# Transposes of a macaron block moved from TensorE to VectorE squares of 32 with stores and loads through DRAM

## The chip, the cores and the metric

The kernel runs on one core of one Trainium2 chip. The metric is the device time of one execution in microseconds (us). Engines: TensorE (PE; PEld is its weight load), VectorE (DVE), ScalarE (ACT), GpSimd (POOL) and SyncE (SP), which issues all DMAs of this kernel.

## The reference

A macaron block on 4096 rows of 128 channels (4 batches of 1024): half of a mixture-of-experts feed-forward, linear attention with 32 heads of 4 channels, and the feed-forward again, each on the layer-normalised rows and added back.

```python
def _L0_ffn_ref(hidden_states, router_w, bias, gate_w, up_w, down_w, sh_gate_w, sh_up_w, sh_down_w):
    topk_idx, tw = _route(x, router_w, bias)            # 4 of 16 experts, out of 2 of 4 groups
    combine = (jax.nn.one_hot(topk_idx, E, dtype=tw.dtype) * tw[..., None]).sum(1)
    h = jnp.einsum('td,edf->etf', x, gate_w)
    u = jnp.einsum('td,edf->etf', x, up_w)
    y = jnp.einsum('etf,efd->etd', jax.nn.silu(h) * u, down_w)
    routed = jnp.einsum('etd,te->td', y, combine)
    sh = jax.nn.silu(x @ sh_gate_w) * (x @ sh_up_w) @ sh_down_w
    return (routed + sh).reshape(hidden_states.shape)
...
x = x + 0.5 * _L0_ffn_ref(_layernorm(x, axis=-1), ...)
x = x + _L0_attn_ref(_layernorm(x, axis=-1), ...)       # a = q k^T, ctx = a v, group norm, out projection
x = x + 0.5 * _L0_ffn_ref(_layernorm(x, axis=-1), ...)
```

## The kernel before

The rows stay in SBUF as X, rows on the partitions. The feed-forward runs in 16 steps t of 512 rows (8 blocks, twice: steps 0 to 7 and 8 to 15), two steps to a pair p. A step has 18 units w: 2 shared experts and 16 routed ones, all computed for all rows. A unit u is, on TensorE, the gate product into `gateP[u % 2]`, the up product into `upP[u % 2]`, and the down product of the unit four before (`LAG`), which adds up in `yP`. Each product is three matmuls of 128x512 in split precision (high and low halves of the weights and of the activations, lines 449, 450 and 453). ScalarE turns the gate with SiLU (843), VectorE multiplies it with the expert's combine weight out of `CB` (T, 1160) and with the up product (A, 1191), ScalarE rounds A to its high half (817) and GpSimd subtracts to get the low half (340). Attention of one batch goes along in each of pairs 2 to 5 (steps 4 to 11), spread over the pair's units.

Each engine has its program written out in order, by units: what stands at `w == 12` is issued there, and semaphores order the engines. TensorE waits before the gate product of unit u for VectorE's T of unit u-2 and before its up product for A of unit u-2, since the banks are two.

The products contract over the channels, so they want the rows with channels on the partitions. Three things are therefore transposed in a step, by TensorE against an identity matrix, into PSUM:

- rows: at w = 17 the normalised rows `XN` of step t+2 become `prepP` (`transpose_next`, 482), and ScalarE copies them to `XT` at the next w = 0 (`next_full`, 746); the high and low halves and the router's logits (490) come from XT at w = 1 and 2;
- outputs: at w = 4 ScalarE copies `yP` of the step before to `YT` (730), at w = 12 TensorE transposes it into `backP` (`transpose_back`, 471), and at w = 13 VectorE adds half of it to X (`residual`, 1078);
- combine weights: the routing (VectorE, w = 2 to 9) leaves them in `comb`; at w = 12 TensorE transposes (`transpose_weights`, 498), ScalarE copies to `CT` (761), and SyncE stores them to DRAM (`combT`, 291) and loads them back, each row spread over all partitions, as eight `CB` tiles of 512 KB (299), each as soon as the experts of the running step are done with its place.

SyncE's queue after the first loads is, for each step: wait for CT, store, wait for the store, eight loads of CB; in steps 8 and on, then the output store of the step before. The row statistics of step t+2 are taken by VectorE at w = 11 and 12 (941, 906 to 915), the reciprocal root by GpSimd at w = 14 (351, 354), the rows normalised by ScalarE at w = 15 and 16 (736).

Of the kernel before, what the change touches and what calls it, by code (L numbers as in the profile page):

```python
# [28 lines left out]
F32 = mybir.dt.float32  # L29
# [19 lines left out]
def macaron_kernel(nc, x, Wqkv_w, Wqkv_b, gn_w, gn_b, out_w, out_b, router_w, bias,  # L49
# [20 lines left out]
    IDENT_AT = 4  # L70
    ATT_OPS = 18
# [8 lines left out]
    with ctx:  # L80
# [23 lines left out]
        YT = sb("YT", [P, BLOCK])  # L104

# [23 lines left out]
        CT = sb("CT", [E * TILES, P])  # L129
# [68 lines left out]

        x_first, x_rest = sem("x_first"), sem("x_rest")
# [10 lines left out]
        y_copied, y_back, x_updated = sem("y_copied"), sem("y_back"), sem("x_updated")  # L210
# [42 lines left out]
        def combine_bank(t):  # L253

            return (upP[0], attP)[t] if isinstance(t, int) and t < 2 else prepP

        @block.sync
        def _(sp):
# [29 lines left out]
            def spread_weights(t, first):  # L288

                sp.wait_ge(ct_ready, t + 1)  # L290
                sp.dma_start(combT[bass.ds(t, 1)].rearrange("o e (j p) -> (o e j) p", p=P),
                             CT[:, :]).then_inc(ct_stored, 16)
                sp.wait_ge(ct_stored, 16 * (t + 1))
                for g in range(SPREAD // CSEM if first else 0, E // CSEM):
                    if not first:

                        sp.wait_ge(gate_weighted, E * (t - 1) + (g + 1) * CSEM)
                    src = combT[bass.ds(t, 1), g * CSEM:(g + 1) * CSEM, :]
                    sp.dma_start(CB[:, g * CSEM:(g + 1) * CSEM, :],
                                 src.broadcast_to([P, CSEM, BLOCK])).then_inc(cb_in[g], 16)  # L300

            def store(t):

                sp.wait_ge(x_updated, t + 1)
                blk = t - NBLK
                dst = out_v[bass.ds(blk // 2, 1), bass.ds(blk % 2, 1)]
                sp.dma_start(dst.rearrange("b h p j d -> (b h p) j d"),
                             X[:, bass.ds(blk * TILES, TILES), :]).then_inc(stored, 16)

            spread_weights(0, True)  # L310
# [18 lines left out]
        def _(pool):  # L329
# [25 lines left out]

# [35 lines left out]
            def pair(p, first, attention, last):  # L391
                n = PAIR * p
                for u in range(PAIR):
# [6 lines left out]
                    if w == 14 and not last:  # L400
                        step_rstd(2 * p + s + 2)
                    if w == 2 and not early and not (last and s == 1):
                        next_low(2 * p + s + 1, (s + 1) % 2)
# [42 lines left out]
        def _(pe):  # L446
# [21 lines left out]
            def transpose_back(t):  # L468
                pe.wait_ge(y_copied, t + 1)
                for j in range(TILES):  # L470
                    mm = pe.transpose(backP[:, j * P:(j + 1) * P], YT[:, j * P:(j + 1) * P], ident[:, :])  # L471
                mm.then_inc(y_back, 1)

            def transpose_next(t):
                pe.wait_ge(xn_ready, 2 * (t + 1))
                if isinstance(t, int) and t == 1:

                    pe.wait_ge(gate_weighted, 2)
                elif not (isinstance(t, int) and t in (0, 2)):
                    pe.wait_ge(ct_ready, t)  # L480
                for j in range(TILES):
                    mm = pe.transpose(prepP[:, j * P:(j + 1) * P], XN[:, j, :], ident[:, :])  # L482
                mm.then_inc(xt_done, 1)

            def logits(t):

                pe.wait_ge(xt_ready, t + 1)
                bank = backP if isinstance(t, int) and t < 2 else prepP
                for j in range(TILES):
                    mm = pe.matmul(bank[:, j * E:(j + 1) * E], XT[:, j * P:(j + 1) * P], RT[:, :],  # L490
                                   start=True, stop=True)
                mm.then_inc(logits_done, 1)

            def transpose_weights(t):
                pe.wait_ge(route_seq, ROUTE_OPS * (t + 1))
                if isinstance(t, int) and t == 0:
                    pe.wait_ge(mul_done, 1)
                pe.transpose(combine_bank(t)[:, 0:P], comb[:, :], ident[:, :]).then_inc(ct_done, 1)

            def attention_stage(u, b):  # L500
# [9 lines left out]
                if u in (9, 14):  # L510

                    g = (u - 9) // 5
                    if g == 0:

                        pe.wait_ge(attended, 2 * (b + 1))
                        pe.wait_ge(x_updated, 2 * (b + ATT0) - 1)
                    else:

                        pe.wait_ge(x_updated, 2 * (b + ATT0))
# [33 lines left out]
                if u == 33:  # L553
                    pe.wait_ge(att_act, ATT_ACT * b + 11)
                    for g, bank in enumerate((attP, backP)):
                        if g == 0:

                            pe.wait_ge(att_seq, v + 18)
                        else:

                            pe.wait_ge(x_updated, 2 * (b + ATT0) + 1)
# [66 lines left out]
            def pair(p, first, attention, last, after=False):  # L628
# [3 lines left out]
                for u in range(6 if first else 0, PAIR + (LAG if last else 0)):  # L632
# [28 lines left out]
                    if w == 12 and not (first and s == 0):  # L661
                        if attention:

                            pe.wait_ge(att_act, ATT_ACT * (p - ATT0) + (5 if s else 2))
                        if s == 0 and after:

                            pe.wait_ge(attended, 2 * (p - ATT0 + 1))
                        transpose_back(t0 + s - 1)
# [32 lines left out]
            for p in range(ATT0, ATT1):  # L701
                pair(p, False, True, False, True)
            for p in range(ATT1, LAST):
                pair(p, False, False, False, p == ATT1)
# [9 lines left out]
        def _(act):  # L714
# [8 lines left out]
            def copy_y(t):  # L723
                act.wait_ge(down_done, UNITS * (t + 1))
                if isinstance(t, int) and t == STEPS - 1:
                    for h in range(2):
# [3 lines left out]
                act.copy(YT[:, :], yP[:, :]).then_inc(y_copied, 1)  # L730

            def normalise(t, blk, part):

                act.wait_ge(rstd_ready, 2 * (t + 1))
                for j in range(part * TILES // 2, (part + 1) * TILES // 2):
# [20 lines left out]
            def copy_weights(t):  # L756
# [4 lines left out]
                act.copy(CT[:, :], combine_bank(t)[0:E * TILES, 0:P]).then_inc(ct_ready, 1)  # L761
# [61 lines left out]
            def pair(p, first, attention, last):  # L823
                n, t0 = PAIR * p, 2 * p
                for u in range(PAIR + (LAG + 1 if last else 0)):
# [39 lines left out]
                    if not (last and s >= 1):  # L865
                        if w == (6 if early else 0):
                            next_full(t0 + s + 1)
# [4 lines left out]
                        if w == (17 if early else 13):  # L872
                            copy_weights(t0 + s + 1)
                    if w in (15, 16) and not last:
                        normalise(t0 + s + 2, 2 * ((p + 1) % BATCH) + s, w - 15)
# [25 lines left out]
        def _(dve):  # L901
# [173 lines left out]
            def residual(t, blk):  # L1075
                dve.wait_ge(y_back, t + 1)
                xb = X[:, bass.ds(blk * TILES, TILES), :].rearrange("p j d -> p (j d)")
                dve.scalar_tensor_tensor(xb, backP[:, :], 0.5, xb, ALU.mult,
                                         ALU.add).then_inc(x_updated, 1)
# [83 lines left out]
            def pair(p, first, attention, last):  # L1163
                n, t0 = PAIR * p, 2 * p
                for u in range(PAIR):
# [27 lines left out]
                    if w == 13 and not (first and s == 0):  # L1193
                        residual(t0 + s - 1, 2 * ((p - 1 + s) % BATCH) + (1 - s))
# [9 lines left out]
                    if w == (12 if early else 11) and not last:  # L1204
# [7 lines left out]
                    if w == (13 if early else 12) and not last:  # L1212
# [105 lines left out]
```

## Time and profile before

| | us |
|---|---|
| median of 3 runs | 665.72 (665.72 to 665.89) |
| the profiled execution | 665.98 |
| its span | 664.2 |
| PE busy | 658.0 (99%) |
| DVE, ACT, POOL busy | 519.2 (78%), 406.4 (61%), 445.1 (67%) |
| DMA queue, share of 16 engines | 31.9% |

The clock that TensorE was granted is full in all 40 slices of the span. The time between the profiled execution's span and its own time is 1.8 us. Busy shares are means over 16 steps; what an edit is worth is read from the place where it stands, in the timeline.

### The profile page before, as it was taken

Reading aid. Unit: us, or ns where it says so; the run is one execution under the profiler, and the core shown is the slowest. Engines: PE = TensorE matmul, PEld = TensorE weight load, DVE = VectorE, ACT = ScalarE, POOL = GpSimd, SP = SyncE. Lnnn points to the kernel's source line nnn. Section 1 sums busy time; section 2 is a strip of 40 time slices with the busy share of each in tenths; the row PEclk is TensorE's granted clock in tenths of the full one; section 3 lists DMA queues with packets and bytes.
Section 4 is the critical chain, followed back from the end, with each engine's and each line's share of the span. In section 5 each row is a group of like instructions: output and inputs, shape, how many; then the busy total and the mean of one; then the engine's idle time right before and its main releaser. Section 6 shows DMA issues by size and latency. Waiting matters only on the chain.

```text
span 664.2 us, 10555 instructions
## 1 busy us (share of the span) xinstructions
PE 658.0 (99%) x3169; PEld 550.7 (83%) x3169; DVE 519.2 (78%) x1441; ACT 406.4 (61%) x817; POOL 445.1 (67%) x385
## 2 busy tenths in 40 slices
PE   8999999999999999999999999999999999999997
PEld 7888888888888888888888888888888888888886
DVE  6896969698785977869778788787785968868664
ACT  5876575656666566666567655676566565655554
POOL 6997666666756678565775667766667666666663
PEclk9999999999999999999999999999999999999999
DMA  9816060603307033070240700604207042250700
GB/s 232 276 51 256 5 252 1 242 14 109 148 0 256 1 120 136 1 255 1 88 168 1 245 12 22 249 1 175 97 20 254 0 162 111 60 212 3 270 0 33
DMA packets 30262, 75.38 MB, mean 113 GB/s; under 512 B 3569, under 2 KB 12545, under 8 KB 30209
## 3 DMA queue, kind: packets, MB, share of 16 engines
q1 hardware_dynamic: 30208, 74.74, 31.9%
q8 instruction: 25, 0.41, 0.2%
q14 instruction: 29, 0.23, 0.1%
HBM read 72.11 MB, written 2.62 MB: 113 GB/s over the span
## 4 chain that ended last, share of the span: by engine, by line
PE 98%; DVE 1%; issue 0%; ACT 0%; POOL 0%; DVEq 0%; POOLq 0%
PE gateP L449 10%; PE yP L453 10%; PE yP L449 10%; PE yP L450 10%; PE upP L449 10%; PE gateP L453 10%; PE upP L453 10%; PE gateP L450 10%; PE upP L450 10%; PE prepP L490 2%; PE attP L507 1%; PE prepP L482 1%; PE backP L471 1%; PE yP L578 1%; PE backP L563 1%; PE attP L563 1%
## 5 line engine op out<-in xcount | busy, mean ns | idle before, releaser
L340 POOL TENSOR_TENSOR A_lo<-A,A_hi 128x512 fp32r<-128x512 f32 x287 | 370.1, 1291 | 203.4 <-ACT A_hi L817 203.4
L843 ACT ACTIVATE gateP<-gateP 128x512 f32<-128x512 f32 x252 | 146.6, 582 | 201.9 <-PE gateP L453 201.0
L1160 DVE TENSOR_TENSOR T<-gateP,CB 128x512 f32<-128x512 f32 x252 | 173.2, 687 | 88.5 <-ACT gateP L843 80.7
L817 ACT CAST A_hi<-A 128x512 fp32r<-128x512 f32 x287 | 176.0, 613 | 11.3 <-DVE A L1191 7.8
L1191 DVE TENSOR_TENSOR A<-upP,T 128x512 f32<-128x512 f32 x254 | 175.6, 691 | 8.7
L449 PE MATMUL gateP<-XT_hi,W_hi 128*128 128x512 f32 x288 | 118.6, 412 | 0.0
L449 PE MATMUL yP<-A_hi,W_hi 128*128 128x512 f32 x288 | 112.6, 391 | 0.0
L453 PE MATMUL yP<-A_lo,W_hi 128*128 128x512 f32 x288 | 112.5, 391 | 0.0
L453 PE MATMUL gateP<-XT_lo,W_hi 128*128 128x512 f32 x288 | 112.5, 391 | 0.0
L450 PE MATMUL gateP<-XT_hi,W_lo 128*128 128x512 f32 x288 | 112.3, 390 | 0.0
L450 PE MATMUL yP<-A_hi,W_lo 128*128 128x512 f32 x288 | 112.1, 389 | 0.0
L449 PE MATMUL upP<-XT_hi,W_hi 128*128 128x512 f32 (+1 forms) x286 | 111.5, 390 | 0.0
L453 PE MATMUL upP<-XT_lo,W_hi 128*128 128x512 f32 (+1 forms) x286 | 111.4, 389 | 0.0
L450 PE MATMUL upP<-XT_hi,W_lo 128*128 128x512 f32 (+1 forms) x286 | 111.1, 389 | 0.0
L453 PEld LDWEIGHTS gateP<-XT_lo,W_hi 128*128 128x128 f32 x288 | 54.0, 188 | 11.7
L453 PEld LDWEIGHTS yP<-A_lo,W_hi 128*128 128x128 f32 x288 | 54.1, 188 | 11.6
L449 PEld LDWEIGHTS yP<-A_hi,W_hi 128*128 128x128 f32 x288 | 54.1, 188 | 11.4 <-POOL A_lo L340 0.2
L450 PEld LDWEIGHTS yP<-A_hi,W_lo 128*128 128x128 f32 x288 | 54.1, 188 | 11.3
L450 PEld LDWEIGHTS upP<-XT_hi,W_lo 128*128 128x128 f32 x286 | 53.7, 188 | 11.5
L453 PEld LDWEIGHTS upP<-XT_lo,W_hi 128*128 128x128 f32 x286 | 53.7, 188 | 11.5
L449 PEld LDWEIGHTS upP<-XT_hi,W_hi 128*128 128x128 f32 x286 | 53.7, 188 | 11.5
L449 PEld LDWEIGHTS gateP<-XT_hi,W_hi 128*128 128x128 f32 x288 | 54.3, 189 | 8.8 <-POOL W_lo L333 0.3
(231 smaller groups left out, 645.2 us busy)
## 6 DMA issues: line engine op xcount, KB each, us to landing
CB<-combT SPq DMA_DIRECT2D x126, 512.0 KB, 6.9
out_dram<-X SPq DMA_DIRECT2D x7, 256.0 KB, 2.0
X<-in_L_attn_x_dram SPq DMA_DIRECT2D x3, 512.0 KB, 9.4
W_in<-in_L_ffn_gate_w_dram SPq DMA_DIRECT2D x4, 256.0 KB, 5.1
W_in<-in_L_ffn_up_w_dram SPq DMA_DIRECT2D x4, 256.0 KB, 5.1
W_in<-in_L_ffn_down_w_dram SPq DMA_DIRECT2D x4, 256.0 KB, 5.5
X<-in_L_attn_x_dram SPq DMA_DIRECT2D x2, 256.0 KB, 3.1
combT<-CT SPq DMA_DIRECT2D x16, 32.0 KB, 1.8
```

The source lines that it names most:

```text
L340: pool.tensor_tensor(A_lo[:, slot, :], A[:, slot, :], A_hi[:, slot, :].bitcast(F32), ALU.subtract).then_inc(low_done, 1)
L449: pe.matmul(dst, hi_w, hi_x, start=start, stop=False)
L450: pe.matmul(dst, lo_w, hi_x, start=False, stop=False)
L453: return pe.matmul(dst, hi_w, lo_x, start=False, stop=stop)
L471: mm = pe.transpose(backP[:, j * P:(j + 1) * P], YT[:, j * P:(j + 1) * P], ident[:, :])
L482: mm = pe.transpose(prepP[:, j * P:(j + 1) * P], XN[:, j, :], ident[:, :])
L490: mm = pe.matmul(bank[:, j * E:(j + 1) * E], XT[:, j * P:(j + 1) * P], RT[:, :], start=True, stop=True)
L563: mm = pe.matmul(bank[:, j * P:(j + 1) * P], XAT[:, g * TILES + j, :], Bm[:, :], start=True, stop=True)
L817: act.copy(A_hi[:, v % SLOTS, :], A[:, v % SLOTS, :]).then_inc(high_done, 1)
L843: act.activation(dst, gateP[u % 2][:, :], ACT.Silu).then_inc(silu_done, 1)
L1160: dve.tensor_tensor(T[:, u % TS, :], silu, weights, ALU.mult).then_inc(gate_weighted, 1)
L1191: dve.tensor_tensor(A[:, u % SLOTS, :], bank[:, :], gated, ALU.mult).then_inc(mul_done, 1)
```

## The change

TensorE keeps only the transposes that start the program (rows of steps 0 to 2, weights of steps 0 and 1, the last step's output) and those of attention. Elsewhere VectorE's 32-bit transpose turns each 32x32 square of a tile in its place, and the squares get to their places by DMA:

- outputs: ScalarE scales yP by 0.5 into YT at w = 4; VectorE turns YT's squares into YB at w = 5; SyncE stores YB to `y_rows` in four DMAs (32 partitions each, runs of 32 floats) and loads it back in rows as YP; GpSimd adds YP to X at w = 13;
- weights: VectorE turns comb into CTB at w = 10, and SyncE stores it in four DMAs; the CB loads are the same, but stand behind the square loads;
- rows: the statistics come at w = 0 and 1, the root at w = 3, the normalisation at w = 9; SyncE stores XN to `x_rows` in rows and loads it back in four DMAs of runs of 32 floats as XB; VectorE turns XB's squares into XT at w = 16.

SyncE's loop is written out. Its order in a step t is: Y of step t-1 out and back, XN of step t+2 out, weights of step t+1 out, XN's squares in, CB of step t+1 in, output store.

```diff
-            def spread_weights(t, first):
+            def spread_weights(t):
                 sp.wait_ge(ct_ready, t + 1)
...
+                    squares = combT[t].rearrange("e (j a c) -> a (e j) c", j=TILES, c=SQUARE)
+                    for a in range(P // SQUARE):
+                        sp.dma_start(squares[a].rearrange("(m r) c -> r m c", r=SQUARE),
+                                     CTB[a * SQUARE:(a + 1) * SQUARE, :].rearrange("r (m c) -> r m c", c=SQUARE)
+                                     ).then_inc(ct_stored, 16)
+            def load_weights(t):
+                sp.wait_ge(ct_stored, weights_stored(t))
...
+            def turn_output(t):
+                sp.wait_ge(y_turned, t + 1)
+                squares = y_rows[t].rearrange("(m c) (b r) -> b c m r", c=SQUARE, r=SQUARE)
+                for b in range(P // SQUARE):
+                    sp.dma_start(squares[b], YB[b * SQUARE:(b + 1) * SQUARE, :]
+                                 .rearrange("c (m r) -> c m r", r=SQUARE)).then_inc(y_stored, 16)
+                sp.wait_ge(y_stored, 64 * (t + 1))
+                if t > 0:
+                    sp.wait_ge(x_updated, t)
+                sp.dma_start(YP[:, :, :], y_rows[t].rearrange("(j p) d -> p j d", p=P)).then_inc(y_in, 16)
+            def store_rows(t):
+                sp.wait_ge(xn_ready, 2 * (t + 1))
+                sp.dma_start(x_rows[t].rearrange("(j p) d -> p j d", p=P),
+                             XN[:, :, :]).then_inc(rows_stored, 16)
+            def load_squares(t):
+                sp.wait_ge(rows_stored, 16 * (t - 2))
+                sp.wait_ge(xt_ready, t)
+                squares = x_rows[t].rearrange("(m c) (b r) -> b c m r", c=SQUARE, r=SQUARE)
+                for b in range(P // SQUARE):
+                    sp.dma_start(XB[b * SQUARE:(b + 1) * SQUARE, :].rearrange("c (m r) -> c m r", r=SQUARE),
+                                 squares[b]).then_inc(rows_in, 16)
...
-            with sp.Fori(1, NBLK + 1) as t:
-                spread_weights(t, False)
-            with sp.Fori(NBLK + 1, STEPS) as t:
-                spread_weights(t, False)
-                store(t - 1)
+            for t in range(1, STEPS):
+                turn_output(t - 1)
+                if t + 2 < STEPS:
+                    store_rows(t + 2)
+                if t + 1 < STEPS:
+                    spread_weights(t + 1)
+                if t + 2 < STEPS:
+                    load_squares(t + 2)
+                if t + 1 < STEPS:
+                    load_weights(t + 1)
+                if t - 1 >= NBLK:
+                    store(t - 1)
...
+            def residual(t, blk):
+                pool.wait_ge(y_in, 16 * (t + 1))
+                xb = X[:, blk * TILES:(blk + 1) * TILES, :]
+                pool.tensor_tensor(xb, xb, YP[:, :, :], ALU.add).then_inc(x_updated, 1)
...
-                    if w == 12 and not (first and s == 0):
...
-                        transpose_back(t0 + s - 1)
-                        if w == 12 and not early:
-                            transpose_weights(t0 + s + 1)
-                    if w == 17 and not last:
-                        transpose_next(t0 + s + 2)
+                    if early and w == 17:
+                        transpose_next(2)
...
-                act.copy(YT[:, :], yP[:, :]).then_inc(y_copied, 1)
+                act.activation(YT[:, :], yP[:, :], ACT.Identity, scale=0.5).then_inc(y_copied, 1)
...
+            def turn_weights(t):
+                dve.wait_ge(route_seq, ROUTE_OPS * (t + 1))
+                if t > 2:
+                    dve.wait_ge(ct_stored, weights_stored(t - 1))
+                dve.transpose(CTB[:, :], comb[:, 0:E * TILES]).then_inc(ct_ready, 1)
+            def turn_output(t):
+                dve.wait_ge(y_copied, t + 1)
+                if t > 0:
+                    dve.wait_ge(y_stored, 64 * t)
+                dve.transpose(YB[:, :], YT[:, :]).then_inc(y_turned, 1)
+            def turn_rows(t):
+                dve.wait_ge(rows_in, 64 * (t - 2))
+                dve.wait_ge(logits_done, t)
+                dve.wait_ge(xt_lo_ready, t)
+                dve.transpose(XT[:, :], XB[:, :]).then_inc(xt_ready, 1)
...
-                    if w == 13 and not (first and s == 0):
-                        residual(t0 + s - 1, 2 * ((p - 1 + s) % BATCH) + (1 - s))
+                    if w == 5 and not early:
+                        turn_output(t0 + s - 1)
+                    if w == 10 and not early and not (last and s == 1):
+                        turn_weights(t0 + s + 1)
+                    if w == 16 and not early and not last:
+                        turn_rows(t0 + s + 2)
```

In the order listings that follow, "waits" names the semaphores that an instruction waits for, and x3 stands for three equal rows. TensorE around the end of unit w = 12 in a plain step, before:

```order
L450 MATMUL yP<-A_hi,W_lo 128x512
L453 MATMUL yP<-A_lo,W_hi 128x512
L471 MATMUL backP<-ident,YT 128x128 [waits y_copied]
L471 MATMUL backP<-ident,YT 128x128 x3
L498 MATMUL prepP<-ident,comb 128x128 [waits route_seq]
L449 MATMUL gateP<-XT_hi,W_hi 128x512 [waits gate_weighted]
```

Now the gate product of w = 13 follows the down product directly:

```order
L513 MATMUL yP<-A_hi,W_lo 128x512
L516 MATMUL yP<-A_lo,W_hi 128x512
L512 MATMUL gateP<-XT_hi,W_hi 128x512 [waits gate_weighted]
L513 MATMUL gateP<-XT_hi,W_lo 128x512
L516 MATMUL gateP<-XT_lo,W_hi 128x512
```

The five transposes are gone from this place, and with them TensorE's waits for YT and for the routing.

VectorE from unit w = 5 to w = 6 of a plain step (L1027 to L1033 are a part of the routing), before:

```order
L1160 TENSOR_TENSOR T<-gateP,CB 128x512 [waits silu_done]
L1191 TENSOR_TENSOR A<-upP,T 128x512 [waits low_done,up_done,gate_weighted]
L1027 TENSOR_TENSOR ahead<-gsc,prepP 128x16x4 [waits route_seq]
L1028 TENSOR_TENSOR prepP<-gsc,prepP 128x64
L1030 TENSOR_TENSOR ahead<-prepP,before 128x16x4 [waits route_seq]
L1033 TENSOR_REDUCE prepP<-ahead 128x16 [waits route_seq]
L1160 TENSOR_TENSOR T<-gateP,CB 128x512 [waits cb_in2,silu_done]
```

The same place now:

```order
L1226 TENSOR_TENSOR T<-gateP,CB 128x512 [waits silu_done]
L1257 TENSOR_TENSOR A<-upP,T 128x512 [waits low_done,up_done,gate_weighted]
L1138 STREAM_TRANSPOSE YB<-YT 128x512 [waits y_stored,y_copied]
L1080 TENSOR_TENSOR ahead<-gsc,prepP 128x16x4 [waits route_seq]
L1081 TENSOR_TENSOR prepP<-gsc,prepP 128x64
L1083 TENSOR_TENSOR ahead<-prepP,before 128x16x4 [waits route_seq]
L1086 TENSOR_REDUCE prepP<-ahead 128x16 [waits route_seq]
L1226 TENSOR_TENSOR T<-gateP,CB 128x512 [waits cb_in2,silu_done]
```

The output's transpose stands ahead of the routing part and of T of unit 6.

VectorE from unit w = 16 to the next step's first units, before:

```order
L1160 TENSOR_TENSOR T<-gateP,CB 128x512 [waits cb_in7,silu_done]
L1191 TENSOR_TENSOR A<-upP,T 128x512 [waits low_done,up_done,gate_weighted]
L1160 TENSOR_TENSOR T<-gateP,CB 128x512 [waits silu_done]
L1191 TENSOR_TENSOR A<-upP,T 128x512 [waits low_done,up_done,gate_weighted]
L1191 TENSOR_TENSOR A<-upP,S 128x512 [waits low_done,up_done,silu_done] x2
```

The same place now:

```order
L1226 TENSOR_TENSOR T<-gateP,CB 128x512 [waits cb_in7,silu_done]
L1257 TENSOR_TENSOR A<-upP,T 128x512 [waits low_done,up_done,gate_weighted]
L1145 STREAM_TRANSPOSE XT<-XB 128x512 [waits xt_lo_ready,logits_done,rows_in]
L1226 TENSOR_TENSOR T<-gateP,CB 128x512 [waits silu_done]
L1257 TENSOR_TENSOR A<-upP,T 128x512 [waits low_done,up_done,gate_weighted]
L1257 TENSOR_TENSOR A<-upP,S 128x512 [waits low_done,up_done,silu_done] x2
```

A transpose that waits for the square loads (`rows_in`) now stands ahead of T and A of unit 17.

## Rows read from the trace of the kernel before

**Rows 1.** The page's chain that ended last, share of the span by engine.
```profile
PE 98%; DVE 1%; issue 0%; ACT 0%; POOL 0%; DVEq 0%; POOLq 0%
```

**Rows 2.** Timeline, ScalarE, step 13: start us, us, line, operation, tiles [idle before].
```profile
566.96 0.58 ACT L843 ACTIVATE gateP<-gateP 128x512 f32<-128x512 f32 x1 [0.93 <-PE gateP L453]
...
569.00 0.58 ACT L843 ACTIVATE gateP<-gateP 128x512 f32<-128x512 f32 x1 [0.93 <-PE gateP L453]
...
571.62 0.58 ACT L843 ACTIVATE gateP<-gateP 128x512 f32<-128x512 f32 x1 [1.51 <-PE gateP L453]
...
579.81 0.58 ACT L843 ACTIVATE gateP<-gateP 128x512 f32<-128x512 f32 x1 [0.16 <-PE gateP L453]
...
582.29 0.60 ACT L843 ACTIVATE S<-gateP 128x512 f32<-128x512 f32 x1 [1.38 <-PE gateP L453]
```

**Rows 3.** Groups: line engine operation out<-in, count | busy us, mean ns | idle before.
```profile
L425 POOL TENSOR_TENSOR X<-X,Mf 128x512 f32<-128x512 f32 x8 | 10.3, 1290 | 0.0
...
L482 PE MATMUL prepP<-ident,XN 128*128 128x128 f32 x64 | 9.6, 272 | 0.0
L471 PE MATMUL backP<-ident,YT 128*128 128x128 f32 x60 | 9.0, 272 | 0.0
L998 DVE RECIPROCAL prepP<-lg 128x64 f32<-128x64 f32 x16 | 9.0, 561 | 0.5
...
L498 PE MATMUL prepP<-ident,comb 128*128 128x128 f32 x14 | 3.8, 272 | 0.0
```

**Rows 4.** Timeline of all engines, step 13.
```profile
552.00 0.59 ACT L730 COPY YT<-yP 128x512 f32<-128x512 f32 x1
...
556.06 0.69 DVE L1191 TENSOR_TENSOR A<-upP,T 128x512 f32<-128x512 f32 x1
...
562.88 0.58 ACT L843 ACTIVATE gateP<-gateP 128x512 f32<-128x512 f32 x1 [0.93 <-PE gateP L453]
...
566.61 0.69 DVE L1191 TENSOR_TENSOR A<-upP,T 128x512 f32<-128x512 f32 x1
...
568.80 0.39 PE L449 MATMUL upP<-XT_hi,W_hi 128*128 128x512 f32 x1
...
570.19 1.29 POOL L340 TENSOR_TENSOR A_lo<-A,A_hi 128x512 fp32r<-128x512 f32 x1 [0.75 <-ACT A_hi L817]
...
575.61 0.50 SPq L291 DMA_DIRECT2D combT<-CT  x1
...
576.73 0.88 ACT L736 ACTIVATE XN<-X,shift,rstd 128x128 f32<-128x128 f32 x2
...
579.11 0.69 DVE L1191 TENSOR_TENSOR A<-upP,T 128x512 f32<-128x512 f32 x1
...
580.42 0.69 DVE L1160 TENSOR_TENSOR T<-gateP,CB 128x512 f32<-128x512 f32 x1 [0.62 <-ACT gateP L843]
...
582.10 0.40 PE L449 MATMUL upP<-XT_hi,W_hi 128*128 128x512 f32 x1
```

**Rows 5.** Timeline of all engines, step 6, the first of an attention pair.
```profile
267.11 0.69 DVE L1191 TENSOR_TENSOR A<-upP,T 128x512 f32<-128x512 f32 x1
...
268.28 0.39 PE L449 MATMUL upP<-XT_hi,W_hi 128*128 128x512 f32 x1
```

**Rows 6.** DMA issues: count, KB each, median us from issue to landing.
```profile
CB<-combT SPq DMA_DIRECT2D x126, 512.0 KB, 6.9
out_dram<-X SPq DMA_DIRECT2D x7, 256.0 KB, 2.0
...
W_in<-in_L_ffn_gate_w_dram SPq DMA_DIRECT2D x4, 256.0 KB, 5.1
...
combT<-CT SPq DMA_DIRECT2D x16, 32.0 KB, 1.8
```

**Rows 7.** Stretches: busy us of PE, PEld, DVE, ACT, POOL, clock, DMA share, GB/s.
```profile
12.00:14.00 2.00, 2.00 (x10) 1.43 (x9) 1.83 (x11) 2.00 (x6) 2.00 (x3) 1.00 1.20 290
586.00:588.00 2.00, 2.00 (x12) 1.73 (x12) 0.07 (x1) 0.68 (x2) 2.00 (x2) 1.00 1.02 414
```

More of the change, by code:

```diff
@@ L70, in macaron_kernel @@
     IDENT_AT = 4
+    SQUARE = 32
     ATT_OPS = 18
@@ L251, in gate_left, with weights_stored @@
             return gate_weighted, E * step + unit - SHARED + 1
-        def combine_bank(t):
-            return (upP[0], attP)[t] if isinstance(t, int) and t < 2 else prepP
+        def weights_stored(t):
+            return 16 * min(t + 1, 2) + 64 * max(t - 1, 0)
         @block.sync
@@ L286, in _ @@
                         (bob[:, :], out_b.unsqueeze(0).broadcast_to([P, P])))
-            def spread_weights(t, first):
+            def spread_weights(t):
                 sp.wait_ge(ct_ready, t + 1)
[L291 to L295, printed above, removed]
+                if t < 2:
+                    sp.dma_start(combT[t].rearrange("e (j p) -> (e j) p", p=P),
+                                 CT).then_inc(ct_stored, 16)
+                else:
+                    squares = combT[t].rearrange("e (j a c) -> a (e j) c", j=TILES, c=SQUARE)
[3 more added lines that the diff above has]
+                                     ).then_inc(ct_stored, 16)
@@ L305, in store @@
                 blk = t - NBLK
[L306 to L310, printed above, removed]
+                sp.dma_start(out_v[blk // 2, blk % 2],
+                             X[:, blk * TILES:(blk + 1) * TILES, :]).then_inc(stored, 16)
+            spread_weights(0)
+            load_weights(0)
             for b in range(2, BATCH):
@@ L399, in pair @@
                         pool.memset(XA[:, :, :], 1.0)
-                    if w == 14 and not last:
+                    if w == (14 if early else 3) and not last:
                         step_rstd(2 * p + s + 2)
+                    if w == 13 and not early:
+                        residual(2 * p + s - 1, 2 * ((p - 1 + s) % BATCH) + (1 - s))
                     if w == 2 and not early and not (last and s == 1):
@@ L626, in first_units, with pair @@
                 down(0, 1, 0)
-            def pair(p, first, attention, last, after=False):
+            def pair(p, first, attention, last):
                 n, t0 = PAIR * p, 2 * p
@@ L865, in pair @@
                     if not (last and s >= 1):
-                        if w == (6 if early else 0):
-                            next_full(t0 + s + 1)
+                        if first and u in (6, UNITS):
+                            next_full(s + 1)
                         if w == (6 if early else 1):
@@ L871, in pair @@
                             route_silu(t0 + s + 1)
[L872 to L875, printed above, removed]
+                        if early and w == 17:
+                            copy_weights(1)
+                    if w in ((15, 16) if early else (9,)) and not last:
+                        for part in (w - 15,) if early else (0, 1):
+                            normalise(t0 + s + 2, 2 * ((p + 1) % BATCH) + s, part)
                     if attention:
@@ L1073, in route @@
                                              ALU.mult, ALU.mult).then_inc(route_seq, 1)
[L1075 to L1079, printed above, removed]
+            def turn_weights(t):
[5 more added lines that the diff above has]
+                dve.wait_ge(y_copied, t + 1)
+                if t > 0:
+                    dve.wait_ge(y_stored, 64 * t)
[5 more added lines that the diff above has]
+                dve.transpose(XT[:, :], XB[:, :]).then_inc(xt_ready, 1)
             def attention_stage(u, b):
@@ L1203, in pair @@
                             route(t0 + s + 1, w - at - 2)
-                    if w == (12 if early else 11) and not last:
+                    if w == (12 if early else 0) and not last:
                         if early:
@@ L1211, in pair @@
                         rows(t0 + s + 2, 2 * ((p + 1) % BATCH) + s)
-                    if w == (13 if early else 12) and not last:
+                    if w == (13 if early else 1) and not last:
                         if early:
```

49 lines of the change are left out of this document (27 added, 22 removed).

## The prediction

> **What bounds the kernel now.** I read the page's chain of waits first: 98% of the chain that ended last is PE, with VectorE at 1% and nothing else of note [rows 1]. An average can hide stages, so next the timeline of one plain step (step 13, one without attention work). A step is 18 units, w = 0 to 17; ScalarE's SiLU of each gate comes as soon as PE's gate product is done, so its starts show PE's pace. From w=11 to w=12 they are 569.00 - 566.96 = 2.04 us apart. From w=12 to w=13, where PE does the transposes of Y and of the weights, they are 571.62 - 569.00 = 2.62, and from w=17 to the next w=0, where it does the transposes of XN, 582.29 - 579.81 = 2.48 [rows 2]. So these transposes lie on the path in full: 0.58 and 0.44 us a step. They are worth that much only while the other engines stay ahead of PE, so the third view is their lead. PE's up product of unit w+2 needs the bank that VectorE frees with A(w). A(10) ends at 566.61 + 0.69 = 567.30 and up(12) starts at 568.80: 1.50 us of lead, the least of VectorE's leads behind w=5 in this step. A(16) ends at 579.80, up(0) of the next step starts at 582.10: 2.30, of which 0.44 is the XN transposes, so 1.86 without them [rows 4]. In the first step of each attention pair VectorE also does that stage's statistics, and A(6) ends at 267.80 against up(8) at 268.28: 0.48 [rows 5].
>
> **What goes.** The XN groups are 64 instructions in 16 groups of four, the Y groups 60 in 15, the weights' 14 [rows 3]. Steps 0 to 2 keep TensorE for XN: 13 groups x 0.44 = 5.7 us. At w=12, 14 steps lose both groups, 14 x 0.58 = 8.1, and the last step has only Y's, which I price like XN's four, 0.44. Sum 14.3 us. ScalarE also loses its copies out of PSUM and VectorE its residual; neither was on the path.
>
> **What comes, engine by engine.**
> VectorE, w=5: one 128x512 transpose. The trace has none. A 128x512 elementwise row takes 0.69 us [rows 4]; I take that. Ends: half of it, 0.35, if it beats the elementwise rate; and 4.5 us, eight times the slowest row per column, the reciprocal's 0.56 us for 64 columns [rows 3]. At 0.69 the plain steps' 1.50 us covers it. In the four first attention steps it does not: 0.69 - 0.48 = 0.21, with the gap around an instruction some 0.25 us, x 4 = 1.0 us of new PE waits. At 0.35 these cost nothing.
> VectorE, w=10 (128x64) and w=16 (128x512): at w=16 it idles 0.62 us before each unit [rows 4], so 0.69 costs 0.07 of 1.86. The row statistics move from w=11, 12 to w=0, 1; the two shared units there have no weighting by CB, so there is room, in attention steps too.
> The Vector Engine page of the Trainium skill (VectorE: DVE Perf Modes, section on the three transpose paths) lists 311 ns for a 128x128 bf16 transpose on VectorE; four times that, an estimate that counts its fixed part four times, is 1.2 us. No run here shows one yet; with 1.2 the attention steps would cost about 3 us in place of 1.0.
> ScalarE, w=9: four normalisations in a row, twice the 0.88 us pair, 1.76, where it idles 0.93 [rows 4]: SiLU(10) is 0.83 late. That and VectorE's 0.69 run side by side, so the larger counts: 1.50 - 0.83 leaves 0.67. Nothing.
> GpSimd: the residual, 1.29 us as its other 128x512 add [rows 3], at w=13, and the rstd at w=3. It idles 0.75 us a unit, and the down product of a unit comes four units behind its gate, about 4 us behind GpSimd [rows 4]. Nothing, if the data is there.
>
> **The round trips, which decide.** Call L the time from the first issue of four square DMAs to the landing of the last: 2048 runs of 128 bytes, 128 a DMA engine. Step 13 with the old times, which hold up to w=12:
> - Y: YT is copied at 552.0 to 552.6; A(5) ends at 556.75; turned at 557.4. Stores landed at 557.5 + L, the load back issued 0.4 later. It lands about 2 us after (the 256 KB output row's 2.0 [rows 6]): 560 + L. GpSimd wants it behind A_lo(11), 570.19 + 1.29 = 571.5, with slack behind that.
> - XN: SiLU(9) at 562.88, its cast beside, four normalisations: ready at about 565.8. SyncE can store the rows then, or at 557.9 + L if that is later; landed 2.0 later.
> - Weights: A(10) at 567.3, some 0.5 late, plus its transpose: 568.0. SyncE issues four stores at 0.50 each, as the one issue before [rows 4]: 570.0.
> - Only then the four square loads of XN: in at 570.0 + L, or 560.3 + 2L where the Y stores hold SyncE up (L over 9.7). VectorE turns them behind A(16), which without the w=12 transposes ends at 579.80 - 0.58 = 579.2. It can stand there for 0.62 + 1.86 - 0.69 = 1.79 us before PE stops: 581.0.
> So PE loses nothing up to L = 10.35 us, and from there 2L - 20.7 a step. Behind the turn in VectorE's queue stand T(17) and A(17), for which PE's gate and up of w=1 wait; XT itself is wanted only in the next step. In attention steps, longer by their own matmuls, the limit is later.
>
> **What is L?** No row shows runs this short in bulk. Nearest: the weight loads of 256 KB in 512-byte runs. In a window full of them 290 GB/s moved over 16 engines with DMA busy throughout [rows 7], 18.1 GB/s an engine: 28 ns a run. If a 128-byte run costs the same, 128 x 28 = 3.6 us, plus one issue of 0.4 and the 1.8 us landing of a small store [rows 6]: 5.8, which I take, since runs of the same count and engine are the nearest row. Below: the bytes alone at the 4 KB loads' 414 GB/s [rows 7], 0.6 us, behind three issues (1.5) and the small store's landing (1.8): 3.9. Above: 512 runs of those loads took 5.1 us to landing with a full queue in front [rows 6], four of them 20.4. With 5.8, Y is stored by 563.3 and the squares are in by 575.8, 3.4 us before VectorE asks. Neither meets the 4 MB of CB loads: SyncE issues these behind the squares, and the last of them, which waits for the step's last weighting (T(17), 580.42 + 0.69 = 581.1), is in 6.9 us later [rows 6], 588, some ten microseconds before the next Y stores.
> A rule of the Trainium skill speaks against this (DMA: Bandwidth & Descriptors, Specifications): under 512 bytes a transfer is below line rate because the DMA reads, modifies and writes. No run here shows it; if it doubled the 28 ns, an estimate, L would be 9.4 and still inside the limit. The same page's rules for kernel authors put a transpose by a rearranged plain DMA at 19 times the hardware DMA transpose; here VectorE does the element moves and the DMA keeps runs of 32 floats; if the rule held all the same, it would be rival 2 far out.
>
> **The sum.** 14.3 - 1.0 = 13.3. The profiled execution took 665.98 us (span 664.2): 652.7. It lies 0.26 above the median of the runs, 665.72, so 652.4, said as 652.5.
>
> **Rivals.**
> 1. The squares come a little late: L from 10.35 to 10.8, or issues nearer 1 us than 0.5 when a queue is full. PE loses up to 1 us in 13 steps: 656 to 665. For it: nothing in the trace is this fine-grained. Against: 3.4 us of room.
> 2. Slower: VectorE at w=16 stands for the squares. The gain is gone at 13 x (2L - 20.7) = 13.3, L = 10.9, 2.4 times the 28 ns a run (less the fixed 2.2). At 3 times, 84 ns, L = 12.8: 13 x 4.9 = 64, 716 us, somewhat less for the longer attention steps; at the upper end of 20.4, 13 x 20.1 = 261, 914. For it: two serial trips through DRAM a step on one queue, whose runs are a quarter of any bulk one before. Against: 64-run stores land in 1.8 us.
> 3. VectorE's 32-bit transpose is slow. At 4.5 us: (4.5 - 1.5) + (4.5 - 0.62 - 1.86) = 5.0 a step, 14 steps 70, 4 attention steps some 1 more: 727. Against: every other copy-like row is 0.6 to 0.7.
> 4. The transposes only filled time that PE would wait anyway: 665.5. Against: leads of 1.5 us and more while PE has no gap.
>
> **Chances.** Forecast (650.5 to 656) 0.66; rival 1 0.12; rival 4 0.04; rival 2 0.14; rival 3 0.04. A measurement of this kernel tells 0.2% (1.3 us) from no change. Faster 0.66 + 0.12 = 0.78, same 0.04, slower 0.18. The range: below, the sum without the attention term and with some 1 us more, 650.5; above, past rivals 1 and 4, 667; about 0.8 lies in it.
>
> **What would show it.** Right: SiLU starts 2.04 apart through w=12, 13 and the step change in plain steps; VectorE's transpose of 128x512 near 0.69; no wait of VectorE on the XB loads; a PE gap of a few tenths near w=8 of the first attention steps only. Wrong: VectorE idle before L1145 on the XB loads, with SiLU starts spread behind it (rivals 1, 2); transposes of several us (rival 3); SiLU still 2.5 apart with no PE work between (rival 4). The forecast falls if four square DMAs take over 10 us.

## The result, and the profile after

The changed kernel takes 659.58 us (median of 4 runs, 659.51 to 659.61) against 665.81 (665.72 to 665.96) for the kernel before, run beside it: ratio 0.9906, interval 0.9889 to 0.9923. It is faster, by 6.2 us, inside the range, but by less than half of the 13.3 us forecast.

| | before | after |
|---|---|---|
| span of the profiled execution, us | 664.2 | 657.5 |
| PE busy | 658.0 | 648.0 |
| DVE busy | 519.2 | 550.5 |
| ACT, POOL busy | 406.4, 445.1 | 400.7, 464.4 |
| DMA queue, share of 16 engines | 31.9% | 43.1% |

PE lost 10 us of work, and the span 6.7. The page's chain, by engine, shows that something stands in between; before, PE was 98% of it [rows 1]:

```profile
PE 91%; DVE 7%; DMA 1%; issue 0%; SPq 0%; ACT 0%; DVEq 0%
```

To see where, I took the time from the first gate product of a step to that of the next. These are the three starts of the changed kernel for steps 6, 7 and 8 (timeline, PE: start us, us, then the instruction):

```profile
247.09 0.39 PE L512 MATMUL gateP<-XT_hi,W_hi 128*128 128x512 f32 x1
...
289.91 0.47 PE L512 MATMUL gateP<-XT_hi,W_hi 128*128 128x512 f32 x1
...
331.52 0.39 PE L512 MATMUL gateP<-XT_hi,W_hi 128*128 128x512 f32 x1
```

Step 6, the first of an attention pair, takes 289.91 - 247.09 = 42.82 us, step 7, the second, 41.61. The same subtraction, as means over the steps of a kind (plain: 2, 3 and 13; first: 4, 6, 8, 10; second: 5, 7, 9, 11), for all kernels of this text:

| kernel | plain | first attention | second attention | median us |
|---|---|---|---|---|
| before | 38.75 | 42.40 | 42.14 | 665.81 |
| after | 37.67 | 42.83 | 41.68 | 659.58 |
| e1: statistics through PSUM | 37.67 | 41.62 | 41.63 | 654.25 |
| e2: outputs turned at w=8 | 37.67 | 42.29 | 41.68 | 657.45 |
| e3: both | 37.67 | 41.24 | 41.63 | 652.7 |
| e4: GpSimd's XT_lo at w=7 | 37.67 | 41.70 | 41.89 | 655.95 |
| e5: before, statistics early | 38.75 | 43.48 | 42.15 | 670.37 |
| e6: e3, product with zb later | 37.67 | 41.24 | 41.38 | 651.69 |
| e7: e6, sum for dev2 in PSUM | 37.67 | 41.24 | 41.22 | 651.0 |

Plain steps gained 1.08 us, the 1.02 of the forecast and a little more. The second attention steps gained 0.46, and the first lost 0.43. Over the eight attention steps the change is worth 338.02 - 338.15 = -0.1 us.

What the plain steps gained shows in SiLU's starts, as in [rows 2]. In step 13 of the changed kernel (timeline, ScalarE) those of w=12, 13, 17 and the next step's 0 are

```profile
564.53 0.58 ACT L895 ACTIVATE gateP<-gateP 128x512 f32<-128x512 f32 x1
...
566.56 0.58 ACT L895 ACTIVATE gateP<-gateP 128x512 f32<-128x512 f32 x1 [0.48 <-PE gateP L516]
...
574.72 0.58 ACT L895 ACTIVATE gateP<-gateP 128x512 f32<-128x512 f32 x1 [0.94 <-PE gateP L516]
...
576.76 0.60 ACT L895 ACTIVATE S<-gateP 128x512 f32<-128x512 f32 x1 [0.94 <-PE gateP L516]
```

2.03 and 2.04 us apart, where the step change took 2.48 before. What is late in the first attention steps shows in the waits of PE's weight loads in the changed kernel (waiter <- waited for: us in total, times, longest us). None of the three rows stands among those of the kernel before:

```profile
PEld gateP L512 <- DVE T L1226: 6.3, 8, 1.0
PEld upP L512 <- DVE A L1257: 2.8, 15, 0.2
...
PEld attP L608 <- ACT zb L851: 1.7, 4, 0.5
```

So PE waits for VectorE, up to 1.0 us at once. VectorE's and GpSimd's groups of the changed kernel (busy us, mean ns) say what made it late:

```profile
L415 POOL TENSOR_TENSOR X<-X,YP 128x512 f32<-128x512 f32 x15 | 19.5, 1300 | 0.0
...
L961 DVE TENSOR_TENSOR parts<-bst 128x4 f32<-128x4 f32 x14 | 16.6, 1188 | 0.0
...
L959 DVE TENSOR_TENSOR parts<-bst 128x4 f32<-128x4 f32 x14 | 13.9, 995 | 0.0
...
L1138 DVE STREAM_TRANSPOSE YB<-YT 128x512 f32<-128x512 f32 x15 | 10.5, 701 | 0.0
...
L1145 DVE STREAM_TRANSPOSE XT<-XB 128x512 f32<-128x512 f32 x13 | 9.1, 701 | 0.0
...
L1198 DVE SCALAR_TENSOR_TENSOR dev<-dev,chvar 128x1 f32<-128x1 f32 x4 | 4.3, 1072 | 0.1
```

The transposes are as priced, 0.70 us. But two additions of four columns, L959 and L961 of the row statistics, cost 1.0 and 1.2 us, more than a transpose of 512 columns. In the kernel before, the same two lines (now 906 and 908) were

```profile
L906 DVE TENSOR_TENSOR parts<-bst 128x4 f32<-128x4 f32 x14 | 4.3, 307 | 0.0
...
L908 DVE TENSOR_TENSOR parts<-bst 128x4 f32<-128x4 f32 x14 | 2.1, 152 | 0.0
```

The timeline of step 6 in the changed kernel, VectorE, GpSimd and PE around w=1, shows when these additions end, and what follows:

```profile
251.19 1.28 POOL L396 TENSOR_TENSOR A_lo<-A,A_hi 128x512 fp32r<-128x512 f32 x1 [0.73 <-ACT A_hi L869]
...
251.62 0.87 DVE L959 TENSOR_TENSOR parts<-bst 128x4 f32<-128x4 f32 x1
...
252.41 0.16 DVE L960 TENSOR_TENSOR parts<-bst 128x4 f32<-128x4 f32 x1
252.42 1.31 POOL L420 TENSOR_TENSOR XT_lo<-XT,XT_hi 128x512 fp32r<-128x512 f32 x1
252.48 1.27 DVE L961 TENSOR_TENSOR parts<-bst 128x4 f32<-128x4 f32 x1
...
258.35 0.68 DVE L1226 TENSOR_TENSOR T<-gateP,CB 128x512 f32<-128x512 f32 x1
...
259.09 0.50 PE L512 MATMUL gateP<-XT_hi,W_hi 128*128 128x512 f32 x1 [0.57 <-DVE T L1226]
```

L959 ends at 252.49, GpSimd's A_lo at 252.47. L961 ends at 253.75, GpSimd's XT_lo, the low half of the next rows, at 253.73. L960, a subtraction between the two additions, starts 0.01 us before XT_lo and takes 0.16. All of these instructions, on both engines, read two operands from SBUF. The delay passes through the statistics of attention and T of w=3 to PE's gate of w=5, which starts 2.89 us behind that of w=4 (256.20) in place of 2.04.

The new trips through DRAM were no part of it. DMA issues of the changed kernel (count, KB, us to landing; those of before are [rows 6]):

```profile
y_rows<-YB SPq DMA_DIRECT2D x60, 64.0 KB, 1.9
...
XB<-x_rows SPq DMA_DIRECT2D x52, 64.0 KB, 2.3
out_dram<-X SPq DMA_DIRECT2D x7, 256.0 KB, 5.3
```

and in step 13 of its timeline (SyncE's queue, then VectorE):

```profile
553.70 1.96 SPq L327 DMA_DIRECT2D y_rows<-YB  x4
557.10 0.38 SPq L333 DMA_DIRECT2D YP<-y_rows  x1
...
565.98 1.96 SPq L346 DMA_DIRECT2D XB<-x_rows  x4
...
574.63 0.70 DVE L1145 STREAM_TRANSPOSE XT<-XB 128x512 f32<-128x512 f32 x1
```

The load of YP waits for the four stores: L was at most 557.10 - 553.70 = 3.40 us here. By the landing times in the trace, L was 3.3 to 4.6 us for the stores of all steps and 3.6 to 4.9 us for the square loads of XN. In step 13 the squares of XN are in by about 565.98 + 1.96 + 2.3 = 570.2, 4.4 us before VectorE turns them, without a wait.

### The profile page after: what moved, and what is told of

Its sections match the earlier page's. It is cut to its first block, busy times and chain, and to the rows that moved or that the text cites. A ratio compares the mean times of both kernels' runs of the same rounds, so it can differ in the third digit from the quotient of the medians.

```text
span 657.5 us, 10122 instructions
## 1 busy us (share of the span) xinstructions
PE 648.0 (99%) x3043; PEld 534.3 (81%) x3043; DVE 550.5 (84%) x1468; ACT 400.7 (61%) x790; POOL 464.4 (71%) x400
## 3 DMA queue, kind: packets, MB, share of 16 engines
q1 hardware_dynamic: 107488, 89.43, 43.1%
## 4 chain that ended last, share of the span: by engine, by line
PE 91%; DVE 7%; DMA 1%; issue 0%; SPq 0%; ACT 0%; DVEq 0%
PE gateP L512 10%; PE upP L512 9%; PE gateP L516 9%; PE gateP L513 9%; PE yP L516 9%; PE yP L512 9%; PE upP L516 9%; PE yP L513 9%; PE upP L513 9%; PE prepP L548 1%; DVE T L1226 1%; PE attP L565 1%; DVE ast L1153 1%; DVE A L1257 1%; DVE parts L961 1%; PE attP L617 1%
```

## The experiments

Theory A: VectorE's small additions with two inputs from SBUF stand until GpSimd's running instruction with two inputs from SBUF ends; at w=1 there are always two in a row, A_lo and XT_lo, while at w=12 of the kernel before only the first addition met the last 0.1 to 0.2 us of one. The rivals B and C stand in the expectations; neither holds the statistics' inputs from SBUF to blame, and C puts the loss on the turn of the outputs, at w=5 of the first attention steps.

**e1: the statistics through PSUM.** Each instruction then reads at most one operand from SBUF.

```diff
-                            stats(t0 + s + 2)
+                            if attention and s == 1:
+                                dve.wait_ge(att_act, ATT_ACT * (p - ATT0) + 5)
+                            stats_in_psum(t0 + s + 2, backP[:, 0:4 * TILES], t0 + s + 2)
```

> The changed kernel (659.6 us) with the row statistics of w = 1 done through PSUM: no VectorE instruction there reads two SBUF tiles any more; the instructions are as many and as long. Theory A: the statistics lose 2 us at w = 1 because two of them, adds of two SBUF tiles, stand until GpSimd's own two-tile instruction ends (0.87 to 1.14 and 1.27 us in place of 0.15); in the first attention steps that takes VectorE's lead at w = 2 from 1.88 to 0.68 us, and TensorE waits about 1.0 us at w = 4 and 5. Then these steps go from 42.83 to about 41.8 us, four times: 655.5. Rival B: w = 0 and 1 have no room for the statistics at all in attention steps, whoever holds the SBUF: the instruction time is the same, so 659.6. Rival C: the turn of the output at w = 5 is the whole loss: 659.6.

Measured 654.25 us (654.05 to 654.66), ratio to before 0.9825 (0.9809 to 0.9841). The seven instructions now take 0.15 to 0.17 us each on average, and PE's waits for T and A shrink to

```profile
PEld upP L512 <- DVE A L1257: 1.7, 9, 0.2
...
PEld gateP L512 <- DVE T L1226: 1.6, 4, 0.4
```

The first attention steps fall by 1.21 us each, 4.8 of the 5.3 us. VectorE's T of w=2 in step 6 shows that statistics which nothing blocks have room. In the kernel before VectorE stands idle ahead of it for 1.56 us,

```profile
256.82 0.69 DVE L1160 TENSOR_TENSOR T<-gateP,CB 128x512 f32<-128x512 f32 x1 [1.56 <-ACT gateP L843]
```

and in e1, with the statistics at w=0 and 1, 0.41 us of this are left:

```profile
252.51 0.69 DVE L1226 TENSOR_TENSOR T<-gateP,CB 128x512 f32<-128x512 f32 x1 [0.41 <-ACT gateP L895]
```

A holds, with 1.2 us more than it expected; the 659.6 of B and C did not come.

**e4: the other partner moved.** The statistics stay as in the changed kernel; GpSimd's XT_lo goes from w=2 to w=7.

```diff
-                    if w == 2 and not early and not (last and s == 1):
+                    if w == 7 and not early and not (last and s == 1):
```

> The changed kernel with GpSimd's low half of XT (128x512, two SBUF tiles) at w = 7 in place of 2; VectorE's program is unchanged. Theory A: the third statistics add at w = 1 meets no GpSimd instruction and falls from 1.27 to about 0.15 us, the first (0.87 to 1.14) stays, as A_lo's subtraction stays; VectorE gains 1.1 us at w = 2, TensorE about 0.9 in each first attention step: 656. Rivals B and C: 659.6, and the add stays as long as it was.

Measured 655.95 us (655.84 to 656.41), ratio 0.9852. The groups of e4:

```profile
L959 DVE TENSOR_TENSOR parts<-bst 128x4 f32<-128x4 f32 x14 | 13.9, 994 | 0.0
...
L961 DVE TENSOR_TENSOR parts<-bst 128x4 f32<-128x4 f32 x14 | 2.2, 154 | 0.0
```

This is the closest test: VectorE's program is unchanged to the letter, and L961 falls from 1188 ns to 154, because a GpSimd instruction went elsewhere. L959, which meets A_lo, stays. The move is not free: the second attention steps rise by 0.21, where XT_lo now pushes A_lo back and L1198, of which below, stands for nearly all of A_lo (1.29 us in place of 1.07).

**e5: the statistics early, alone.** The kernel before, with only the statistics moved; neither transposes on VectorE nor squares.

```diff
-                    if w == (12 if early else 11) and not last:
+                    if w == (12 if early else 0) and not last:
...
-                    if w == (13 if early else 12) and not last:
+                    if w == (13 if early else 1) and not last:
```

> The kernel before, with the row statistics of the step after next moved from w=11 and 12 to w=0 and 1 and nothing else changed. Theory A (VectorE's two-input additions from SBUF stand until GpSimd's running two-input instruction ends): the two additions at w=1 take 0.8 to 1.3 us each as in the kernel after, against 0.37 or less before; in the four first attention steps the lead at w=3 was 0.82 and falls by some 1.9, so TensorE waits about 1.0 us in each: 865.86 less 200, that is 665.9 + 4.2 = 670.1 (668.9 to 670.9). Theory B (the additions are long only because of what else the changed kernel does: the transposes on VectorE, the small DMAs): they stay at 0.15 to 0.4 us, the move costs about 0.6 us of lead per step, and the time is 665.9 (665.6 to 666.4).

(The sum there starts from the 665.86 us that the kernel before took in the first series.) Measured 670.37 us (670.26 to 670.58), ratio to before 1.0067 (1.0051 to 1.0082): slower by this move alone. The groups of e5:

```profile
L908 DVE TENSOR_TENSOR parts<-bst 128x4 f32<-128x4 f32 x14 | 16.6, 1188 | 0.0
...
L906 DVE TENSOR_TENSOR parts<-bst 128x4 f32<-128x4 f32 x14 | 14.6, 1043 | 0.0
```

L908 has the length of L961 and L906 is within 0.05 us of L959, without any other part of the changed kernel. The first attention steps rise by 1.09 us; plain and second ones stay. What e5's expectation calls B falls. Its working has two slips that cancel: the lead at w=3 (from the end of A(3) to the start of up(5)) was 0.37 us before and not 0.82, and the lead at w=2 fell by 1.2 us, from 1.88 to 0.67, and not by 1.9. That its time came out so close is in part luck.

**e2 and e3: the turn of the outputs.** Just behind its place in first attention steps, w=5, VectorE's lead was 0.48 us [rows 5]; e2 puts it at w=8 there, e3 has this and e1's edit.

```diff
-                    if w == 5 and not early:
+                    if w == (8 if attention and s == 0 else 5) and not early:
```

> The changed kernel with VectorE's turn of the output at w = 8 in place of 5 in the first step of each attention pair alone, where TensorE's attention product makes room. Theory A: only the waits behind w = 5 in these steps go, about 0.5 us each: 4 x 0.5 = 2.0, so 657.6. Rival C, the turn is the whole loss of these steps (1.45 us each against steps without it): 659.6 - 5.8 = 653.8. Rival B: as theory A at most.

> Both edits, statistics through PSUM and the turn at w = 8 in the first attention steps. Theory A: the two losses are of different origin and add up, 4.1 + 2.0: 653.5, with these steps near 41.4 us. Rival C: no more than the second edit alone, 653.8 and that one the same; rival B: 657.6.

Measured 657.45 us (657.43 to 657.59) and 652.7 (652.56 to 652.75; ratio 0.9801, 0.9785 to 0.9817). On top of e1 the move is worth 0.38 us in each first attention step. That is the wait that the prediction had priced at 0.25. C falls: with the statistics as they were, e2 got 2.1 us of the 7.1 that were missing.

**e6: what the second attention steps still lacked.** In e3 these took 41.63 us against a forecast of 41.12. Step 7 of e3, all engines, around w=12 (zb is the shift of the group norm, spread to a tile by ScalarE):

```profile
314.02 0.62 ACT L869 CAST A_hi<-A 128x512 fp32r<-128x512 f32 x1 [0.69 <-DVE A L1257]
...
315.18 0.48 ACT L851 ACTIVATE zb<-dmean,gb,gsc 128x128 f32<-128x128 f32 x1
315.33 0.39 PE L516 MATMUL yP<-A_lo,W_hi 128*128 128x512 f32 x1
...
315.71 0.30 PEld L608 LDWEIGHTS attP<-WoT,ATs 128*128 128x128 f32 x2 [0.42 <-ACT zb L851]
```

The same place in the kernel before:

```profile
319.78 0.48 ACT L799 ACTIVATE zb<-dmean,gb,gsc 128x128 f32<-128x128 f32 x1
...
321.35 0.60 PE L471 MATMUL backP<-ident,YT 128*128 128x128 f32 x4
...
321.78 0.30 PEld L551 LDWEIGHTS attP<-WoT,ATs 128*128 128x128 f32 x2
```

In the kernel before, the transposes of Y and of the weights stood on PE between that down product and attention's product with ATs and zb. With them gone, PE arrives before ScalarE has zb. But their going is only half of it: before, zb was there at 320.26, 1.52 us ahead of that product's weight load, of which the transposes made 0.67, so that their going alone would have left 0.85. The other half is that zb itself comes later, 2.18 us behind the start of the gate product of w=12 in e3 (313.48) against 0.96 before (319.30). ScalarE stands 0.69 us for A(10) ahead of its rounding, and zb is behind that rounding in its queue; VectorE's lead at w=10 has fallen from 1.43 to 0.18 us, by its turn at w=5 and by L1198 at w=6. e6 is e3 with that product at w=13, and the copy of its result one unit later.

```diff
-                if u == 30:
+                if u == 31:
...
                     pe.wait_ge(att_act, ATT_ACT * b + 10)
...
-                if u == 31:
+                if u == 32:
                     act.wait_ge(att_pe, 12 * b + 10)
```

> The third experiment's kernel (statistics through PSUM, output transposed at w=8 in first attention steps), with TensorE's product with zb moved from w=12 to w=13 of the second attention step and ScalarE's copy of its result one unit later. Theory Z (what kept the second attention steps at 41.61 instead of 41.1 is that the removed transposes of outputs and weights stood between the down projection and that product and hid ScalarE's making of zb): the wait for zb, 4 times 0.4 us, goes, w=12 falls from 2.70 to about 2.3, the time to 651.1 (650.8 to 651.5). Rival V (VectorE's lead of 0.03 us at w=7 sets these steps): no change, 652.7.

Measured 651.69 us (651.45 to 652.17), ratio 0.9787 (0.9774 to 0.9801). The wait is gone, but it gave 0.25 us a step and not 0.4, and the time is just outside the range: w=12 falls from 2.71 us to 2.08, but w=13 and 14 of these steps take 0.26 and 0.11 us more.

**e7: one more instruction with two inputs from SBUF.** In the second attention steps L1198, a part of the group norm's variance, reads dev and chvar from SBUF while A_lo runs. e7 keeps one of them, chvar, in PSUM.

```diff
-                    dve.tensor_reduce(chvar[:, :], quad[:, :], AX.X, ALU.add)
+                    dve.wait_ge(att_pe, 12 * b + 8)
+                    dve.tensor_reduce(attP[:, 3 * P + 1:3 * P + 2], quad[:, :], AX.X, ALU.add)
...
-                    dve.scalar_tensor_tensor(dev2[:, :], dev[:, :], dev[:, :], chvar[:, :],
+                    dve.scalar_tensor_tensor(dev2[:, :], dev[:, :], dev[:, :], attP[:, 3 * P + 1:3 * P + 2],
```

> The same with the group variance's sum kept in PSUM, so that the addition to dev2 reads one operand from SBUF only. Theory A: that instruction falls from 1.07 to about 0.2 us in the four second attention steps and the lead at w=7 rises from 0.03 to about 0.9 us; the time falls by 0 to 0.5 us against the kernel with the late zb: 651.0 (650.6 to 651.3). If its length is the form's own cost it stays above 1 us and the time at that kernel's. Rival V: the second attention steps fall to about 41.1 here and not in the kernel with the late zb alone: 650.7.

Measured 651.0 us (650.88 to 651.59), ratio 0.9775 (0.9762 to 0.9789), the fastest of all. Its instruction, as a group of e7:

```profile
L1199 DVE SCALAR_TENSOR_TENSOR dev<-dev,attP 128x1 f32<-128x1 f32 x4 | 0.9, 215 | 0.1
```

1072 ns in the changed kernel, 215 here. VectorE's lead at w=7 (from the end of A(7) to up(9)) rises from 0.13 us in e6 to 0.95 (the 0.03 of the expectations was a slip), the second attention steps fall to 41.22, and PE is 98% of the chain, as in e1, e3 and the kernel before:

```profile
PE 98%; DVE 1%; issue 0%; ACT 0%; POOL 0%; DVEq 0%; POOLq 0%
```

VectorE's gain also reaches ScalarE. Step 7 of e7:

```profile
314.46 0.48 ACT L851 ACTIVATE zb<-dmean,gb,gsc 128x128 f32<-128x128 f32 x1
```

zb ends 1.41 us behind the start of the gate product of w=12 (313.53), where it was 2.18 in e3 and PE's weight load came free at 1.81 (315.71 - 0.42 - 313.48). So with L1198 mended the product would hardly have waited for zb at its old place either; this is an estimate from these times, since no run has e7's edit without e6's. What e6 and e7 gave one after the other is not two separate causes.

## Why the prediction was right in direction and wrong in size

- **What goes: right.** 0.58 and 0.44 us a step were forecast and 1.08 came in plain steps. In e7, where nothing new waits, the attention steps give 42.40 - 41.24 = 1.16 and 42.14 - 41.22 = 0.92, and the whole is 665.9 - 651.0 = 14.9 us against the forecast saving of 14.3.
- **VectorE's transposes: right in length, too small in the wait.** 0.701 us for 128x512 where 0.69 was taken, far from the estimate of 1.2. Turning the outputs at w=5 cost the first attention steps 0.38 us in place of 0.25, shown by e1 against e3. This term was 0.55 us too small.
- **The round trips: right in the verdict.** L was at most 4.9 us, forecast 5.8, limit 10.35. A 128-byte run did not cost more than the 28 ns of the 512-byte runs in [rows 7]. Rivals 1 and 2 fall; rival 3 falls with the transposes; rival 4 with the plain steps. How the time grows once L passes the limit was not tried. (Rival 2's L at three times the price a run is 3 x 3.6 + 2.2 = 13.0 and not 12.8, its time then 721 and not 716; nothing hangs on it.) The range was kept by its width: 659.6 lies in the band of rival 1, 656 to 665, but no load of squares was late.
- **ScalarE and GpSimd: right.** The residual took 1.300 us, forecast 1.29; nothing waits for it.
- **The step that failed: "The row statistics move from w=11, 12 to w=0, 1; the two shared units there have no weighting by CB, so there is room, in attention steps too."** It put the move at nothing without a row of the new place, and so gave the statistics their old durations there. For these there was room, as e1 shows: 0.41 us of VectorE's idle time ahead of T(2) are left, and the lead at w=3, the least of these steps before, is 0.37 us before and in e1 (the working read only the 0.48 behind w=5). But the place has a neighbour. At w=1 GpSimd is in the middle of A_lo and then XT_lo, and the two additions take 2.2 us in place of 0.46. In the changed kernel the lead at w=2 falls from 1.88 us to 0.67, and behind w=3 PE waits. It cost the first attention steps 1.2 us each, 5.3 in all with what little the others lost (after against e1), and it costs the kernel before 4.5 by itself (e5).
- **A second gap, in "14 x 0.58":** in the second attention steps PE came earlier by the removed transposes, and ScalarE's zb came later behind VectorE. The prediction looked at ScalarE in a plain step alone and has no row on zb. This wait cost 1.0 us (e3 against e6), and L1198, which before started while GpSimd stood idle (219 ns) and now stands for A_lo, 0.7 more (e6 against e7); by the times of zb in e7, a part of the 1.0 is L1198's too.

The account: the changed kernel took 7.1 us more than 652.5. The statistics make 5.3, the turn's missing part 0.55, zb 1.0 and L1198 0.7, together 7.6; the saving was some 0.5 larger than forecast.

Could it have been read from the trace of before? Two rows of the timeline, step 13 of the kernel before, VectorE, have it:

```profile
571.13 0.36 DVE L906 TENSOR_TENSOR parts<-bst 128x4 f32<-128x4 f32 x1
...
571.49 0.15 DVE L908 TENSOR_TENSOR parts<-bst 128x4 f32<-128x4 f32 x1
```

Two additions of one shape, one 2.4 times as long as the other, and the long one ends at 571.49, where GpSimd's A_lo ends at 570.19 + 1.29 = 571.48 [rows 4]. The groups show it too, 307 against 152 ns. Twins of unequal length were the question to ask.

The Trainium skill has the rule (SBUF — State Buffer, section SBUF: two separate sides): VectorE and GpSimd share a pair of SBUF ports under an exclusive lock, and of a VectorE instruction with two SBUF inputs and a GpSimd instruction that reads SBUF the one that starts first has it to its end, while the other stands still. The traces here agree, to 0.02 us in the ends above. Instructions with one input in PSUM (T, 0.686 us on average) or one input at all (the transposes) showed no such lengthening. Whether GpSimd is held up by VectorE in turn, no run here shows. Nor do the traces tell which goes first when both start within 0.01 us: L960 above, 0.01 us ahead of XT_lo, got through, while in step 7 of e4 L1198, 0.01 us ahead of A_lo (306.65 against 306.66), took 1.31 us.

## What to carry to other kernels

When a small instruction is moved, its duration does not move with it: look at what the neighbouring engine runs at the new place, and prefer, for VectorE's short additions in a kernel where GpSimd is busy, an operand in PSUM. When work is taken from the engine on the path, list what the other engines must have finished behind that work, all of them, and what delays it in their own queues (here ScalarE's zb, behind a rounding that waited for VectorE), because that is what is late next. An average over kinds of steps (here plain, first and second of a pair) hides a gain in one and a loss in another; price the kinds apart.

## What the runs showed of the hardware

- Two-input VectorE additions of 4 columns took 0.15 us where no GpSimd instruction was under way and up to 1.27 beside GpSimd's two-input SBUF subtraction of 1.31: the price was the rest of GpSimd's instruction.
- VectorE's 32-bit transpose in squares of 32 took 0.70 us for 128x512 and 0.235 for 128x64, close to elementwise work of the same size (0.69 for A).
- Four DMAs of 64 KB in runs of 128 bytes, 2048 runs, landed within 3.3 to 4.9 us of the first issue; SyncE was 1.96 us issuing them in step 13. The 256 KB output rows, which went to landing in 2.0 us before [rows 6], took 5.3 in the changed kernel; nothing waited for them.
